# Rotary stage of the first step by token tile, and projections moved between the prologue and steps 0 and 1

**Trace summary.** How to read it: one execution, slowest core, us unless ns; L and a number is a source line. 1 busy time by engine, 2 the same in 40 slices (tenths; PEclk the granted TensorE clock), 3 DMA queues, 4 the chain that set the end, 5 groups by cost and what they waited for, 6 DMA issues and landing times.

```text
span 540.7 us, 8972 instructions
## 1 busy us (share of the span) xinstructions
PE 466.9 (86%) x3202; PEld 344.1 (64%) x3202; DVE 392.6 (73%) x1026; ACT 224.0 (41%) x484; POOL 271.8 (50%) x189
## 2 busy tenths in 40 slices
PE   0983879999998999998989998999999886989355
PEld 0983657768585867575767867575857652558244
DVE  4899887678685766878794769788746887675642
ACT  2720354644623445443435253535342351504441
POOL 4185193645728282766728372948364493001340
PEclk9997789999999999999999999999999996999779
DMA  8407313341462131304460312224430313320001
GB/s 241 159 8 189 90 28 82 116 103 45 95 209 60 44 75 25 94 11 104 165 173 21 80 38 65 54 56 122 134 84 0 89 30 86 110 79 2 1 19 58
DMA packets 31900, 43.88 MB, mean 81 GB/s; under 512 B 7408, under 2 KB 12400, under 8 KB 31856
## 3 DMA queue, kind: packets, MB, share of 16 engines
q1 hardware_dynamic: 27584, 38.46, 26.9%
q10 hardware_dynamic: 4272, 4.85, 3.0%
HBM read 13.80 MB, written 4.19 MB: 33 GB/s over the span
## 4 chain that ended last, share of the span: by engine, by line
PE 64%; DVE 25%; ACT 5%; issue 2%; DMA 2%; SPq 0%; POOL 0%; ACTq 0%; DVEq 0%
DVE sp L1027 7%; PE sp L481 6%; PE gp L453 6%; PE pv L525 6%; PE gp L454 6%; PE gp L455 5%; PE dn L525 5%; PE tp L505 5%; PE tp L500 3%; PE tp L466 2%; ACT prob L792 2%; DVE qkT_lo L1016 2%; PE gp L396 2%; PE sp L396 2%; PE gp L397 1%
## 5 line engine op out<-in xcount | busy, mean ns | idle before, releaser
L1027 DVE CUSTOM_DVE_ANT_0 sp<-sp,mask_q 128x128 f32<-128x128 f32 (+3 forms) x256 | 121.4, 511 | 46.2 <-PE sp L481 44.2
L792 ACT ACTIVATE prob<-tp 128x512 f32<-128x512 f32 x150 | 82.0, 602 | 71.6 <-PE tp L505 68.8
L481 PE MATMUL sp<-k_stack,q_stack 96*128 96x128 f32 (+3 forms) x256 | 77.8, 362 | 20.4 <-DVE rowmax L1027 13.6
L453 PE MATMUL gp<-wqkv_hi,hT_hi 128*128 128x384 f32 x256 | 91.5, 357 | 2.3 <-ACT v L773 2.3
L454 PE MATMUL gp<-wqkv_lo,hT_hi 128*128 128x384 f32 x256 | 87.6, 342 | 0.0
L1324 POOL TENSOR_TENSOR ss<-ss,half_neg 128x32 f32<-128x32 f32 x16 | 87.0, 5440 | 0.2
L455 PE MATMUL gp<-wqkv_hi,hT_lo 128*128 128x384 f32 x256 | 87.1, 340 | 0.0
L1334 POOL TENSOR_TENSOR rot<-qk,rope_c 128x512 f32<-128x512 f32 x32 | 40.8, 1297 | 75.9 <-ACT qk L772 74.6
L772 ACT COPY qk<-gp 128x256 f32<-128x256 f32 x64 | 23.9, 374 | 109.9 <-PE gp L455 96.3
L481 PEld LDWEIGHTS sp<-k_stack,q_stack 96*128 96x128 f32 x256 | 45.3, 198 | 36.6 <-DVE rowmax L1027 27.5
L505 PE MATMUL tp<-q_stack,k_stack 97*128 97x384 f32 (+2 forms) x240 | 67.1, 361 | 0.0
(11 more groups left out here) (216 smaller groups left out, 854.5 us busy)
## 6 DMA issues: line engine op xcount, KB each, us to landing
q_stack<-qkT_hi SPq DMA_DIRECT2D x128, 64.0 KB, 2.0
k_stack<-qkT_hi SPq DMA_DIRECT2D x120, 64.0 KB, 2.0
q_stack<-qkT_lo SPq DMA_DIRECT2D x64, 64.0 KB, 2.0
x<-in_L_attn_x SPq DMA_DIRECT2D x4, 1024.0 KB, 5.5
out<-x SPq DMA_DIRECT2D x16, 256.0 KB, 2.2
k_stack<-qkT_lo SPq DMA_DIRECT2D x60, 64.0 KB, 2.0
xh<-in_L_attn_x ACTq DMA_DIRECT2D x3, 1024.0 KB, 6.5
prob<-in_L_attn_w_qkv SPq DMA_DIRECT2D x3, 384.0 KB, 6.0
```

Source lines behind the costliest of these rows:

```text
L453: pe.matmul(dst, a_hi[:, i, :], w_hi[:, i], start=(i == 0), stop=False)
L481: mm = pe.matmul(bank[:, lo:lo + width], q_st[:, j, t * P:(t + 1) * P], k_st[:, j, 0:width], start=(i == 0), stop=True, skip_group_check=True)
L792: act.activation(prob[:, v, :], tp[v % 2][:], ACT.Exp, scale=SM_SCALE).then_inc(s_exp, 1)
L1027: ins = dve.tensor_tensor_reduce(out=src, in0=src, in1=mask_q[:, N - w:N], scale=1.0, scalar=NEG, op0=ALU.add, op1=ALU.max, accum_out=m[:, ...
```

**Old kernel.**

| what | value |
|---|---|
| median of 3 runs | 544.04 us (541.47 to 547.4) |
| the profiled execution's own time | 542.48 us |
| its span in the profile | 540.7 us |
| mean granted clock of TensorE | 0.962 |
| busy: TensorE / VectorE / GpSimd / ScalarE | 86% / 73% / 50% / 41% |
| chain that ended last: TensorE / VectorE / ScalarE | 64% / 25% / 5% |
| median from issue to landing of a stack transfer | 2.0 us |
| VectorE on one FFN weight tile in step 0 | 69.28 to 75.45 us |

**Task.**

```python
def attention(x, w_qkv, w_out, q_gamma, k_gamma):          # x: layernorm of the input
    q, k, v = split(x @ w_qkv, 3)                          # 16 heads of 32
    q, k = rmsnorm(q, q_gamma), rmsnorm(k, k_gamma)        # over the 32 of a head
    q = q * cos + rotate_half(q) * sin                     # k likewise
    attn = softmax(where(causal, q @ k.T / sqrt(32), NEG))
    return (attn @ v) @ w_out

def ffn(x, weight):                                        # x: layernorm again
    # blocks of 128 to fp8 and back, for x and weight
    return quant_dequant(x) @ quant_dequant(weight).T

x = x + attention(layernorm(x), ...)
x = x + ffn(layernorm(x), weight)
```

**Patch.** The rotary stage of step 0 (squares, sums, sine and cosine parts, power, product) is done for each of the four token tiles by itself, and its last product goes from GpSimd to VectorE. The rotary tables are loaded ahead of the second part of the q, k, v weights, and folded ahead of that part's low halves. All four tiles of projection 2 are done before step 0, two of them in the banks `pv` and `dn`; step 0 does tiles 0 and 1 of projection 3 in their place, and step 1 tiles 2 and 3. The first stack is issued as 16 transfers from SyncE and 8 from ScalarE (before: 12 and 12), the second as 20 and 4 (before: 24 and 0). The four FFN weight tiles are quantised before step 0, in step 0, 2 and 3 (before: two ahead of step 0, one in steps 0 and 2), and transposed in steps 0, 1, 3 and 4.

```diff
@@ -54,8 +54,8 @@
 H_AT = ((), (), (0, 1), (2, 3), ())
-WFFN_AT = {(0, 0): 0, (0, 1): 1, (1, 0): 2, (3, 0): 3}
-WFFN_BANK = (3, 2, 3, 3)
+WFFN_AT = {0: 0, 1: 1, 3: 2, 4: 3}
+WFFN_BANK = (3, 3, 3, 3)
@@ -161,6 +161,10 @@
         slot = gp + sp_
+        def qkv_bank(s, t):
+            return (pv, dn)[t] if s == 2 and t < 2 else gp[t % 2]
@@ -343,6 +351,10 @@
+                if s == 1:
+                    stack_rows(q, s, hg, ((0, 0), (1, 0), (2, 1)), qkT_hi, s_qk_hi)
+                    stack_rows(q, s, hg, ((2, 0), (1, 1)), qkT_lo, s_qk_lo)
+                    return
                 stack_rows(q, s, hg, ((0, 0), (1, 0), (2, 1), (0, 1)), qkT_hi, s_qk_hi)
@@ -354,15 +366,15 @@
                 q.dma_start(xh[:, t, :], x_t[0][:, t, :]).then_inc(s_x0[t], 16)
-            load_w_qkv(q, 1, [s_wpart1] * G)
             q.dma_start(table, rope).then_inc(s_tload, 16)
...
             q.dma_start(gamma[:, 1, :], k_gamma.rearrange("(o n) -> o n", o=1).to_broadcast([P, HD])).then_inc(s_tload, 16)
+            load_w_qkv(q, 1, [s_wpart1] * G)
             load_w_qkv(q, 2, [s_wpart2] * G)
...
                 q.dma_start(wffn_stage[t], w_ffn[t * P:(t + 1) * P, :]).then_inc(s_wffn_ld, 16)
-            stack_rows(q, 0, 0, ((0, 0), (1, 0)), qkT_hi, s_qk_hi)
+            stack_rows(q, 0, 0, ((0, 0), (1, 0), (2, 1)), qkT_hi, s_qk_hi)
             stack_rows(q, 0, 0, ((2, 0),), qkT_lo, s_qk_lo)
@@ -444,9 +454,11 @@
                 if blocks[0] == 0 and t >= 2:
-                    pe.wait_ge(s_raw, TT * s + t - 1)
+                    pe.wait_ge(s_raw, TT + t + 1 if s == 2 else TT * s + t - 1)
+                elif blocks[0] == 0 and s == 3:
+                    pe.wait_ge(s_raw, TT * 2 + t + 3)
                 a_hi, a_lo = hT_hi[:, t], hT_lo[:, t]
-                dst = gp[t % 2][:, 0:QKV_G]
+                dst = qkv_bank(s, t)[:, 0:QKV_G]
                 w_hi, w_lo = (w.rearrange("p g (c n) -> p g c n", c=3)[:, :, :, hg * P:(hg + 1) * P]
@@ -706,9 +720,10 @@
-                    early = G * 2 if first and hg == 0 else 0
                     for c in range(G * TT):
-                        if more2 and c >= early:
+                        if s == 0 and G <= c < G * 3:
+                            project(3, 3, c // G - 1, [c % G])
+                        elif s == 1 and c >= G * 2 or s > 1 and more2:
                             project(s + 2, (hg + 2) % G, c // G, [c % G])
@@ -741,12 +756,13 @@
             pe.wait_ge(s_wlo, 2 * G)
-            for t in range(TT):
+            for t in range(2):
                 project(1, 1, t)
             transpose_qk(0)
-            pe.wait_ge(s_raw, TT * 2)
+            for t in range(2, TT):
+                project(1, 1, t)
             pe.wait_ge(s_wlo, G * len(W_PARTS))
-            for t in range(2):
+            for t in range(TT):
                 project(2, 2, t)
@@ -765,18 +781,23 @@
                 act.wait_ge(s_qkv, TT * s + t + 1)
-                if t == 0 and not (isinstance(s, int) and s == 0):
-                    act.wait_ge(s_rsum, s)
+                if s == 1:
+                    act.wait_ge(s_rsum, t + 1)
+                elif t == 0 and s > 1:
+                    act.wait_ge(s_rsum, steps_done(s - 1))
                 if t == 0 and not (isinstance(s, int) and s < 4):
                     act.wait_ge(s_pv, 3 * (s - 3))
-                act.copy(qk[:, t, :], gp[t % 2][:, 0:2 * P]).then_inc(s_qk, 1)
-                act.copy(v[:, hg, t, :], gp[t % 2][:, 2 * P:3 * P]).then_inc(s_raw, 1)
+                act.copy(qk[:, t, :], qkv_bank(s, t)[:, 0:2 * P]).then_inc(s_qk, 1)
+                act.copy(v[:, hg, t, :], qkv_bank(s, t)[:, 2 * P:3 * P]).then_inc(s_raw, 1)
...
                 act.wait_ge(s_qk, TT * (s + 1))
-                if isinstance(s, int) and s == 0:
-                    act.wait_ge(s_fold, 6)
                 act.activation(tmp[:], qk[:], ACT.Square).then_inc(s_sq, 1)
+            def square_tile(t):
+                act.wait_ge(s_qk, t + 1)
+                act.wait_ge(s_fold, 6)
+                act.activation(tmp[:, t, :], qk[:, t, :], ACT.Square).then_inc(s_sq, 1)
@@ -895,13 +916,19 @@
                         ffn_ln_apply(b - 1, 2 * half)
-                    if more2:
+                    if s == 0:
+                        for t in range(TT):
+                            copy_qkv(2, 2, t)
+                        square(2)
+                    elif more2:
                         copy_qkv(s + 2, (hg + 2) % G, 0)
...
                         qk_hi(s + 1)
+                    if s == 0:
+                        stack_rows(act, 1, 1, ((0, 1),), qkT_hi, s_qk_hi)
                     if half in (0, 1) and not first:
                         ffn_ln_apply(b - 1, 2 * half + 1)
-                    if more2:
+                    if more2 and s > 0:
                         for t in range(1, TT - 1):
...
                     act.dma_start(f(q_stack[SHIFT_ROW:SHIFT_ROW + 1, hg % 2, :, :]), f(negmax[:])).then_inc(s_m, 16)
-                    if more2:
+                    if more2 and s > 0:
                         copy_qkv(s + 2, (hg + 2) % G, TT - 1)
@@ -948,20 +975,24 @@
                 copy_qkv(0, 0, t)
+                square_tile(t)
             act.wait_ge(s_wpart2, 16 * G)
-            for i in range(2):
+            split_hi(*W_PARTS[2], 3)
+            copy_qkv(0, 0, 2)
+            square_tile(2)
+            split_hi(*W_PARTS[2], 0)
+            copy_qkv(0, 0, 3)
+            square_tile(3)
+            for i in (1, 2):
                 split_hi(*W_PARTS[2], i)
-            copy_qkv(0, 0, 2)
-            for i in range(2, G):
-                split_hi(*W_PARTS[2], i)
-            copy_qkv(0, 0, 3)
-            square(0)
-            act.wait_ge(s_wlo, G * len(W_PARTS))
-            for t in range(TT):
+            act.wait_ge(s_wlo, 2 * G + 1)
+            for t in range(2):
                 copy_qkv(1, 1, t)
+            qk_hi(0)
+            copy_qkv(1, 1, 2)
+            stack_rows(act, 0, 0, ((0, 1),), qkT_hi, s_qk_hi)
+            copy_qkv(1, 1, 3)
             square(1)
-            qk_hi(0)
-            stack_rows(act, 0, 0, ((2, 1), (0, 1)), qkT_hi, s_qk_hi)
             stack_rows(act, 0, 0, ((1, 1),), qkT_lo, s_qk_lo)
@@ -1104,11 +1134,14 @@
-            def wffn_quant(t):
+            def wffn_scale(t):
                 dve.wait_ge(s_wffn_ld, 16 * TT)
+                for k in range(QC_V - 1):
+                    quantise(k, wffn_stage[t], scl[:, 0, :], s_wq, (QC + 1) * t)
+            def wffn_round(t):
                 at = (QC + 1) * t
-                for k in range(QC_V):
-                    quantise(k, wffn_stage[t], scl[:, 0, :], s_wq, at)
+                quantise(QC_V - 1, wffn_stage[t], scl[:, 0, :], s_wq, at)
                 dve.wait_ge(s_wq, at + QC_V)
@@ -1150,13 +1183,13 @@
                             normalise(s - 1, k)
-                    if first:
-                        for t in [t for (h, _), t in WFFN_AT.items() if h == hg]:
-                            wffn_split(t)
+                    if s in WFFN_AT:
+                        wffn_split(WFFN_AT[s])
                     if hg == 0 and not last:
                         ln_shift(b + 1)
-                    if first and hg in (0, 2):
-                        wffn_quant(2 + hg // 2)
+                    if s in (0, 2, 3):
+                        wffn_scale((1, 0, 2, 3)[s])
+                        wffn_round((1, 0, 2, 3)[s])
                     if first and hg == 3:
@@ -1214,16 +1245,56 @@
             dve.wait_ge(s_fold, 6)
-            split_lo(2)
-            square_sums(0)
-            sin_part(dve, 0)
-            rotated(0)
-            wffn_quant(0)
+            split_lo(1)
+            def tile_sums(t):
+                sums = ss[:, 2 * HG * t:2 * HG * (t + 1)]
+                dve.wait_ge(s_sq, t + 1)
+                dve.tensor_reduce(sums, tmp[:, t].rearrange("p (h n) -> p h n", n=HD), AX.X, ALU.add).then_inc(s_ss, 1)
+                dve.wait_ge(s_ss, t + 1)
+                dve.tensor_scalar(sums, sums, 1.0 / HD, RMS_EPS, ALU.mult, ALU.add).then_inc(s_ssv, 1)
+            def tile_rotated(t):
+                raw = qk[:, t].rearrange("p (i j n) -> p i j n", i=2, j=HG)
+                t4 = tmp[:, t].rearrange("p (i j n) -> p i j n", i=2, j=HG)
+                for i in range(2):
+                    for h in range(2):
+                        sin = rope_s[:, i, t, h * HALF:(h + 1) * HALF].unsqueeze(1).to_broadcast([P, HG, HALF])
+                        dve.tensor_tensor(t4[:, i, :, h * HALF:(h + 1) * HALF],
+                                          raw[:, i, :, (1 - h) * HALF:(2 - h) * HALF], sin, ALU.mult).then_inc(s_sin, 1)
+                dve.wait_ge(s_sin, 4 * (t + 1))
+                dve.wait_ge(s_cos, 2 * (t + 1))
+                dve.tensor_tensor(rot[:, t], rot[:, t], tmp[:, t], ALU.add).then_inc(s_rsum, 1)
+            def tile_product(t):
+                dve.wait_ge(s_rrs, t + 1)
+                dve.wait_ge(s_rsum, t + 1)
```

(88 more changed lines are left out.)

**Estimate beforehand.** Before the first scores, latency and not TensorE was taken to bound the kernel. Terms of -5, -2.5, -2 and +2 us summed to -7.5, from 544.0 to 536.5 us, range 530.5 to 543.

**After the run.** The kernel now needs 0.96% more time.

The changed kernel takes 549.38 us as a median of 13 runs (547.46 to 552.03), the kernel before 544.04, of 13 as well (540.95 to 550.06). The ratio is 1.0096, with a 95% interval of 1.007 to 1.0123: about 1% slower, where 7.5 us less were forecast. The ratios leave out runs more than 1.5% above the fastest of their kernel, and can differ a little from the quotient of the medians.

A forecast was written before the change was run, and what follows sets the result against it.

The forecast's parts named there:

- The rotary stage by tile brings the stack forward by 5 us: Before step 0: only 1.4 us of the power follows the last tile, so stack issue moves from 38.94 to 33.5 us.
- The transfers land 2 us after their issue, and the first scores start at 45.5 us: Before step 0: SyncE's 16 issues take 10.1 us, landing about 2 us; first scores at 45.5 us, -5 us.
- The clock stays up and step 0 becomes 2.5 us shorter: Step 0: moved projection 2 matmuls fill the hole, the clock should stay up, the score part is not stretched: -2.5 us.
- Step 1 loses 24 matmuls and 2 us: Step 1: 24 matmuls fewer where TensorE is full, partly hidden by row maxima on VectorE: -2 us.
- The displaced tile costs 2 us in step 3: Later steps: an FFN tile, about 6 us on VectorE, moves there; one lands in step 3, partly idle: +2 us.
- the adverse case: Steps 0 to 3: issues, rotary instructions and FFN tile delay VectorE, start gain lost, 550 us; over 1% slower: 0.05.

**Why the prediction was wrong.**

**The main cause.** The change moves the quantisation of one FFN weight tile out of the prologue, and another ends up in step 3. There it costs 2.7 us: step 3 took 26.05 to 26.08 us in all four kernels traced with the new schedule, and 23.38 to 23.40 in all four with the old one. What should have paid for it, an earlier start, did not come: a 1 MB load of x met the last transfers of the first stack, one of which took 5.7 us to land and not 2.0, and step 0 started at 50.15 us in place of 50.49. With the FFN schedule alone undone the kernel was level with the one before (ratio 1.0009), and with the load alone held back until the first stack had landed it was level too (0.998). With both it was no better (1.0001), since the tile put back then holds the start itself, at 48.58 in place of 45.75 us.

**The rotary stage by tile brings the stack forward by 5 us: right.** The issue began at 33.95 us, 5 us before the 38.94 of the kernel before, for the forecast 33.5; the power of the last tile took 1.68 us for 1.4. Its sixteen issues on SyncE took 10.3 us for 10.1.

**The transfers land 2 us after their issue, and the first scores start at 45.5 us: the first step that failed.** That 2.0 us was a median over a kernel in which no load crossed the stack at that point. The prediction moved transfers from one queue to the other, and did not ask what the relieved queue would issue next. Before, ScalarE issued twelve stack transfers and then the load, at 46.98 us; after, eight and then the load, at 43.11, ahead of SyncE's last one. Its last two transfers took 5.6 and 5.7 us to land, and TensorE stood still for 2.02 us. With the load held until the stack had landed no stack transfer took longer than 2.2 us, step 0 began at 45.75 us, close to the forecast 45.5, and the kernel took 543.64 us. The Trainium skill has the rule, in "DMA: Bandwidth & Descriptors", section "Issuing engines are not separate DMA queues": what scalar, sync or gpsimd issue runs on the same 16 DMA engines and interleaves. The trace agrees, with 5.7 us against 2.0 for a transfer to land. The step also overlooked a second gate: in the kernel before, the first row maximum, at 50.49 us, followed an FFN tile on VectorE without a gap, although TensorE had begun the scores at 48.44. The change removed that gate, by moving the tile, and so the price in step 3 belongs to this gain.

**The clock stays up and step 0 becomes 2.5 us shorter: wrong.** The moved projection matmuls did fill the hole before step 0 (TensorE was busy for 7.98 us from 40 to 50 us, for 3.31), but the clock was 0.51 from 50 to 54 us and 0.50 from 66 to 74. More to the point, even with the load held, step 0 took 26.76 us, 26.13 before. Its score part, from the first row maximum to the last, took 12.18 us at a mean clock of 0.58 in the kernel before and 11.79 us at 0.86 with the load held: 0.4 us less at the faster clock, and not 2.5. After its row maxima VectorE has some 14 us of work without a gap, statistics, sums, one FFN tile and the rotary sum (62.32 to 76.43 us in the changed kernel), and the next step cannot start before that. It started 0.75 us later still, as TensorE, which had waited 2.89 us where the kernel before had projection matmuls, was late with the next scores.

**Step 1 loses 24 matmuls and 2 us: wrong in sign.** It took 27.01, 27.70, 26.85 and 27.94 us in the four traces with the moved projections, and 26.39, 25.97, 25.96 and 26.67 in the four without: about 1 us more for less work. The removed matmuls had filled TensorE's waits at the head of step 1; with them gone, it went on at half clock, 18 matmuls in 6 us, where with them put back it did 35 in 6 us at clock 1.00. The traces of all eight kernels measured agree: from 4 to 8 us after the first row maximum of step 1 the granted clock was 0.50 to 0.53 in the four with the moved projections, and 0.88 to 1.00 in the four without. "TensorE: Matmul & The Clock Gate" of the Trainium skill (section "What's actually happening") says that the clock is set by how busy the engine has recently been; the trace agrees, with a clock of 0.50 from 66 to 74 us behind the wait of 2.89 us. This is a smaller matter than the two above: with the projections alone put back the kernel took 550.02 us, no less.

**The displaced tile costs 2 us in step 3: right in mechanism,** 2.7 measured: 4.9 us of work, of which a wait of 2.2 us on VectorE took up a part.

Up to step 4 the traces give -0.34 before step 0, and then +0.89, +0.62, +0.01 and +2.69 for steps 0 to 3, together +3.87; the medians give +5.34. The 1.5 us between them stay open. At one and the same mean clock of 0.950 three runs of the changed kernel took 549.34 to 549.40 us and six of the kernel before, taken beside the experiments, 545.0 to 546.88 (median 545.7). That is 3.7 us, near the 3.87, and suggests that the rest goes with the clock. In step 4 and later the two traces differ by 5.6 us more in stretches at a lower clock, but the clock differs between executions of one kernel (the mean clock of 13 runs of the changed kernel lies between 0.941 and 0.956), and no experiment here isolates these stretches. The forecast for the adverse case, 550 us with nothing of the start surviving, came close in time by luck, as its path was another: it had VectorE late in each of steps 0 to 3, and VectorE was late by its tile in step 3 alone. Step 2 took 23.05 to 23.08 us in every kernel.

**What to carry to other kernels.**

When transfers are moved from one queue to another, look at what stands next in the relieved queue and when it will now start; a large load that nobody needs yet should wait for the small ones that somebody does. Before work is moved out of a stage to let it start sooner, check that nothing else holds that stage: here two gates had to be opened, and the price of opening one, 2.7 us in step 3, was paid in any case. Matmuls that stand where TensorE would wait anyway may be free: here taking them away shortened nothing, and cost the clock.

**What the runs showed of the hardware.**

Transfers of two queues delay each other: 64 KB stack transfers on SyncE's queue took 5.6 and 5.7 us to land beside a 1 MB load on ScalarE's queue, and the same ones 2.0 us with the load held back. Which ones were late went by the moment of the load: with the load issued at 43.11 us those issued from 43.0 us on, two of the last four; with it issued at 41.09 us (the kernel with its FFN schedule undone) all four, issued from 41.0 to 42.9 us, with 5.6 to 6.0 us.

A VectorE instruction was held up by a GpSimd product, and not by its power. In the kernel before, an operation on 128x512 that takes 0.43 us lasted 2.02 when it started at 46.27 us, while GpSimd multiplied `rot` by `ss` (45.88 to 48.00). With the held load in the kernel before it was the same, 2.02 us at 45.06 beside the product from 44.68 to 46.80. In the kernel before the same operation took 0.43 us at 72.84, during GpSimd's power (72.49 to 78.08), and in the changed kernel 0.41 us at 43.94, again during the power (42.71 to 48.23). "Advanced Engine Details and Errata" of the Trainium skill (section "Mode Summary") says that VectorE's second port to SBUF is shared with GpSimd, so that GpSimd instructions and those of VectorE that use both ports block each other; the long instruction agrees, the short one under the power shows that a busy GpSimd alone is not enough.
